# First layer: the product's rows copied from PSUM to SBUF by ScalarE and scaled there in place by VectorE

**Trace summary.** The page is one execution under the profiler, slowest core; times in us unless marked ns, Lnnn a source line. Parts: engine busy times, 40 slices in busy tenths (PEclk is TensorE's granted clock), DMA queues, the critical chain, the costliest instruction groups (busy, mean ns, idle before and its releaser), DMA issues.

```text
span 894.8 us, 22490 instructions
## 1 busy us (share of the span) xinstructions
PE 795.7 (89%) x6665; PEld 651.1 (73%) x6665; DVE 636.8 (71%) x2253; ACT 559.2 (63%) x1232; POOL 502.1 (56%) x697
## 2 busy tenths in 40 slices
PE   2989988999789997888998876799999999999987
PEld 2878877888778885655766653478877887887986
DVE  5668887888888776785778994677768675454663
ACT  0747766776567785655766732467676767666674
POOL 2424887888678766594057777777676322111220
PEclk8989999999999999999999997999999999999999
DMA  9722525052428215687888859766877776534453
GB/s 374 295 71 120 209 105 214 28 215 79 165 66 279 83 36 162 205 261 231 243 233 240 252 173 333 274 201 217 264 258 258 237 240 213 170 113 119 131 174 121
DMA packets 107322, 171.40 MB, mean 192 GB/s; under 512 B 10788, under 2 KB 73828, under 8 KB 105668
## 3 DMA queue, kind: packets, MB, share of 16 engines
q1 hardware_dynamic: 99012, 153.18, 51.1%
q0 software_dynamic: 8192, 16.79, 6.1%
HBM read 134.51 MB, written 29.39 MB: 183 GB/s over the span
## 4 chain that ended last, share of the span: by engine, by line
PE 55%; DVE 14%; POOL 13%; issue 9%; DMA 3%; SPq 3%; ACT 2%; DVEq 1%; ACTq 0%; POOLq 0%
PE ps L1275 11%; PE ps L1173 10%; PE ps L1570 6%; PE ps L795 4%; POOL expert_rows L537 4%; POOL work L1000 4%; PE ps L811 3%; PE ps L1592 3%; PE ps L1265 3%; PE ps L1288 3%; PE ps L1580 2%; DMA adjT<-expert_rows 2%; PE ps L1586 2%; PE ps L783 1%; POOL work L1488 1%
## 5 line engine op out<-in xcount | busy, mean ns | idle before, releaser
L1000 POOL DMA_INDIRECT work<-expert_out,work x128 | 140.3, 1096 | 41.6 <-issue 35.2
L537 POOL DMA_INDIRECT expert_rows<-work x128 | 134.7, 1053 | 44.6 <-issue 28.9
L1570 PE MATMUL ps<-work,adjT 128*128 128x129 f32 x1024 | 131.9, 282 | 9.3 <-DVE work L1373 9.3
L1173 PE MATMUL ps<-adjT,work 128*128 128x512 f32 x256 | 126.5, 619 | 13.6 <-DVE work L1041 13.6
L1275 PE MATMUL ps<-tables,espace 128*128 128x128 f32 x1024 | 132.8, 276 | 3.6 <-ACT tables L1256 2.1
L1570 PEld LDWEIGHTS ps<-work,adjT 128*128 128x128 f32 x1024 | 122.8, 196 | 9.3 <-issue 9.3
L1275 PEld LDWEIGHTS ps<-tables,espace 128*128 128x128 f32 x1024 | 124.3, 192 | 4.5 <-issue 2.7
L1238 POOL TENSOR_SCALAR work<-work 128x1 f32<-128x1 f32 x64 | 16.9, 264 | 150.6 <-DVE espace L1229 92.8
L823 ACT ACTIVATE adjT<-ps,eb 128x512 f32<-128x512 f32 x92 | 58.2, 684 | 56.7 <-PE ps L795 49.1
L1256 ACT ACTIVATE tables<-ps,btab 128x128 f32<-128x128 f32 x256 | 79.4, 366 | 21.7 <-issue 13.2
L1221 DVE TENSOR_TENSOR espace<-espace,ws 128x512 f32<-128x512 f32 x128 | 81.9, 680 | 10.0 <-DMA espace<-in_wr 10.0
(11 more groups left out here) (192 smaller groups left out, 1768.1 us busy)
## 6 DMA issues: line engine op xcount, KB each, us to landing
adjT<-in_adjT SPq DMA_DIRECT2D x65, 512.0 KB, 5.1
espace<-in_wr SPq DMA_DIRECT2D x64, 512.0 KB, 4.3
adjT<-in_adjT SPq DMA_DIRECT2D x7, 4096.0 KB, 14.1
adjT<-expert_rows SPq DMA_DIRECT2D x46, 256.0 KB, 3.2
expert_out<-work SPq DMA_DIRECT2D x46, 256.0 KB, 3.5
work<-espace SPq DMA_DIRECT2D x46, 128.0 KB
expert_rows<-work SPq DMA_DIRECT2D x18, 256.0 KB, 3.3
espace<-s_out_rows SPq DMA_DIRECT2D x8, 512.0 KB, 5.3
```

The costliest lines, as they stand in the source:

```text
L537: G.indirect_dma_start(xs_rows, bass.IndirectOffsetOnAxis(slot[:, ring, k, i:i + 1], 0), zhl[:, ring, i, :], None).then_inc(r_scat[phase(t ...
L1000: G.indirect_dma_start(yg[:, par, i, k, :], None, y_rows[q], bass.IndirectOffsetOnAxis(places[:, par, i, k:k + 1], 0)).then_inc(c_gath[par ...
L1173: mm = M.matmul(agg, xsC[:, par, m], adjT[:, slot_of(t.g), h * HALF:(h + 1) * HALF, m * P:(m + 1) * P], start=(m == 0), stop=(m == TB - 1))
L1570: mm = M.matmul(ps[:, t.s % 2, 0:D + 1], adjT[:, p, i, m * P:(m + 1) * P], xn[:, p * TB + m, :], start=(m == 0), stop=(m == TB - 1))
```

**Timings so far.**

- time, median of 3 runs: 899.76 us (899.19 to 900.97)
- profiled execution: 896.65 us, span 894.8 us
- granted TensorE clock, mean: 0.972
- busy: TensorE matmuls: 795.7 us (89%)
- busy: VectorE: 636.8 us (71%)
- busy: ScalarE: 559.2 us (63%)
- busy: GpSimd: 502.1 us (56%)

**Reference program.**

```python
def _L0_gnn_ref(x, adjacency, epsilon, W1, b1, rms_weight, W2, b2):
    B, N, D, H = (8, 1024, 128, 512)
    def _rmsnorm(h, w, eps=1e-6):
        var = jnp.mean(jnp.square(h), axis=-1, keepdims=True)
        return h * jax.lax.rsqrt(var + eps) * w
    neighbor_sum = jnp.einsum('bnm,bmd->bnd', adjacency, x)
    agg = epsilon * x + neighbor_sum
    h = jnp.einsum('bnd,dh->bnh', agg, W1) + b1
    h = jax.nn.silu(_rmsnorm(h, rms_weight))
    out = jnp.einsum('bnh,hd->bnd', h, W2) + b2
    return out

x = x + _L0_gnn_ref(_layernorm(x), adj, ...)      # the change is here
x = x + _L0_ffn_ref(_layernorm(x), ...)           # 8 experts, top 2
x = x + _L1_gnn_ref(_layernorm(x), adj, ...)
x = x + _L1_ffn_ref(_layernorm(x), ...)           # 16 experts, by route
```

**Modification.** ScalarE, after the sum of squares (whose unused output becomes bf16), copies the bank into one of three SBUF buffers `u`. VectorE scales that buffer in place instead of reading the bank. TensorE's wait for a free bank is on ScalarE's copy of the tile two before (`s_sq`, lag 10) instead of VectorE's scaling (`s_u`, lag 12).

```diff
+UB = 3
@@ buffers
-        u = wa([2, H0])
+        u = wa([UB, H0])
-        junk = wa([H0])
         junk_n = wa([N], BF16)
+        junk = wa([H0], BF16)
@@ VectorE
                 if t := tile(12):
                     dve.wait_ge(s_rms, t.n + 1)
-                    at_least(dve, s_silu, t.n - 1)
-                    V.scalar_tensor_tensor(u[:, t.s % 2], ps[:, 3 + t.s % 2], rsA[:, t.s % 4, 1:2], rmsw[:],
+                    V.scalar_tensor_tensor(u[:, t.n % UB], u[:, t.n % UB], rsA[:, t.s % 4, 1:2], rmsw[:],
                                            ALU.mult, ALU.mult).then_inc(s_u, 1)
@@ ScalarE
                 if t := tile(12):
                     act.wait_ge(s_u, t.n + 1)
                     at_least(act, s_st, t.n - 1)
-                    S.activation(su[:, t.s % 2], u[:, t.s % 2], ACT.Silu).then_inc(s_silu, 1)
+                    S.activation(su[:, t.s % 2], u[:, t.n % UB], ACT.Silu).then_inc(s_silu, 1)
@@
                 if t := tile(10):
                     act.wait_ge(s_h, t.n + 1)
                     at_least(act, s_rms, t.n - 3)
-                    S.activation(junk, ps[:, 3 + t.s % 2], ACT.Square, accum_out=ssA[:, t.s % 4, 0:1]).then_inc(s_sq, 1)
+                    S.activation(junk, ps[:, 3 + t.s % 2], ACT.Square, accum_out=ssA[:, t.s % 4, 0:1])
+                    at_least(act, s_silu, t.n - UB + 1)
+                    S.copy(u[:, t.n % UB], ps[:, 3 + t.s % 2]).then_inc(s_sq, 1)
@@ TensorE
                 if t := tile(10):
                     pe.wait_ge(s_aggc, t.n + 1)
-                    at_least(pe, s_u, t.n - 1)
+                    at_least(pe, s_sq, t.n - 1)
                     bank = ps[:, 3 + t.s % 2]
```

**Forecast.** The prediction took TensorE to bound the first layer. 5 us from the earlier bank release and 1 to 2 us from the scaling out of SBUF made 6 to 7 us, giving 893.5 us, between 887 and 900.5.

**Effect.** Change in run time: +1.1%.

The changed kernel took 909.09 us (908.32 to 912.3), the kernel before 899.48 us measured beside it: a ratio of 1.0111, 95% interval 1.0081 to 1.0141. It is slower by about 9.6 us, and lies outside the range forecast.

The account below looks back on a forecast made before the run.

Parts of the forecast that it names:

- TensorE sets the pace of the layer: First layer, up to about 340 us: TensorE is busy 35 to 39 of every 40 us and sets the pace.
- TensorE's wait for the bank goes, and SiLU takes its place; this is worth 5 us: First layer: 21.9 us in 16 waits before the first product go; the rest returns on SiLU before the transposes; gain 5 us.
- The 0.3 us a step: Transposes could start at about 254.8 instead of 255.09: 0.3 us less, not the wait's mean 1.4 us; sixteen such steps.
- The scaling out of SBUF is quicker, 1 to 2 us on the path: VectorE's scaling reads SBUF instead of the bank; some 16 to 30 of 64 lie on the path, 1 to 2 us.
- the 0.07 taken from another operation: A 512-wide VectorE operation on SBUF takes 680 ns against 750 ns.
- ScalarE's copy fits into its idle time: First layer: copy of about 579 ns a tile, 37 us in all, fits, ScalarE being busy 26 to 30 of 40 us.
- The later row sum does no harm, since the scaling finds its factor ready: Row sum reaches GpSimd 0.6 us later, but the factor is ready at 253.73 for the scaling that began at 256.49.
- The strongest way to the other side: ScalarE falls behind and the time is 905 us: Steps with the routing copy: SiLU and transposed copy up to 0.6 us late in 16 to 32 steps; chance of slower 0.15.

**Why the prediction was wrong.**

The main cause of the loss: with the copy as its source, VectorE's scaling has both its inputs in SBUF (the rows and the norm's weights), and while it runs GpSimd's operations are held up. In much of the layer GpSimd has no slack: from one routing factor to the next it never pauses longer than 0.32 us, so what holds it up makes the group longer (19.26 us before, 20.20 after). This is shown from both sides. In the kernel before, a scaling whose first input was a constant array in SBUF, with no copy added, took 908.85 us beside 898.78, ratio 1.0122; with the same array and the second input in the PSUM bank it took 899.43 us beside 898.98, ratio 0.9996. The routing group took 20.27 us in the first and 19.25 us in the second. GpSimd's 0.57 us operation on a row factor (L1481) took 0.97 us in the changed kernel when begun during a scaling, and its busy time in the first layer rose from 220.1 to 235.9 us for the same work.

The Trainium skill states this in "SBUF — State Buffer", section "Who interferes with whom": two SBUF inputs on VectorE contend with GpSimd's reads of SBUF; with at most one, and outside the modes in which VectorE uses both of its ports, there is no contention. By that rule, the pair of runs agrees: 1.0122 against 0.9996.

Step by step (a routing group is the stretch from one of GpSimd's factors for the routing, made once for four tiles, to the next):

- **TensorE sets the pace of the layer.** This step failed for nearly half of the layer. TensorE is busy most of the time, but seven of the fifteen routing groups go by GpSimd's order: 134.7 us before and 141.5 us after, 6.8 us of the 8.2 us by which the layer grew.
- **TensorE's wait for the bank goes, and SiLU takes its place; this is worth 5 us.** The first half was right: the 21.9 us of waiting before the first product were gone, and TensorE waited 17.7 us for SiLU before the transposes. Besides, 10.1 us of waiting for ScalarE's copy of the transposed sums appeared, which the sum did not have. The size is not borne out. With TensorE's old wait put back into the change the time was 913.34 us, ratio 1.0167 against 1.0111 for the change; but the waits of TensorE were 27.0 us with the old wait and 27.8 us without, its idle time in the layer 33.2 and 32.2 us, and the granted clock 0.95 and 0.98. By estimate from the length of a routing group at full clock (20.32 and 20.19 us) the earlier release was worth some 2 us. The 0.3 us a step were read off a step in which the product, at 254.23, was not held back: by its row (start, duration) the neighbour sum before it ran until 254.36.

```profile
252.36 2.00 PE L1570 MATMUL ps<-work,adjT 128*128 128x129 f32 x16
```

- **The scaling out of SBUF is quicker, 1 to 2 us on the path.** This step failed, and it decided the outcome. The scaling became 0.03 us shorter (0.75 to 0.72), not the 0.07 taken from another operation, and even that is not the source's doing: with the row sum's signal given ahead of the copy the same scaling out of SBUF took 0.75 us. And the source was counted only as a duration on VectorE. What it did to GpSimd beside it was left out. The source put in alone, without a copy, cost 1.2%, about 10 us; with TensorE's wait as before, the change took 913.34 us and the kernel with the copy alone 900.9 us, 12.4 us more, a part of which may be the clock (granted 0.95 and 0.98 in the layer). A term forecast at -1 to -2 us was about +10 us.
- **ScalarE's copy fits into its idle time.** Right, nearly: with the copy alone the kernel took 900.9 us, ratio 1.0028 (1.0002 to 1.0054), some 2 us.
- **The later row sum does no harm, since the scaling finds its factor ready.** The outcome was right: giving the signal ahead of the copy left the ratio at 1.011. But this was the only slack of GpSimd's that was looked at, and the 16.9 us for which GpSimd waits for the row sum lie wholly outside the seven groups that it paces. GpSimd also makes the factor of each routing group, and VectorE waited for that in the kernel before already, 10.1 us over 60 to 340 us (its operation L471 for GpSimd's L528). The wait became 20.3 us. The way that the delay takes to TensorE is read from the trace: a held-up GpSimd operation, the later routing factor, VectorE's next work and ScalarE's copy for TensorE.
- **The strongest way to the other side: ScalarE falls behind and the time is 905 us.** The side was possible, the cause was not this one: all of ScalarE's added work came to some 2 us.

Measured singly, the copy cost about 2 us and the source about 10; both together with TensorE's old wait cost 14.6 us, at a lower clock than the others, and the change as a whole 9.6 us. How much of the difference of 5 us is the earlier release and how much the clock is not settled, as said above.

**What to carry to other kernels.**

When an operand of VectorE moves from PSUM to SBUF, look at its other operand, and at what GpSimd does during the operation: here a second SBUF input cost 1.2% without making VectorE's instruction longer. The sign in a profile is an engine whose count of instructions is unchanged and whose busy time rises (GpSimd, 220 to 236 us); split its durations by what runs beside them. And before a wait is removed from one engine, list the waits that already come from every engine beside it: 10 us of VectorE waiting for GpSimd said that GpSimd's order was on the path. The busy share did not say so (GpSimd 220 of 310 us); the longest pause of the engine between two such waits did (0.32 us).

**What the runs showed of the hardware.**

- Beside a 0.72 us scaling with two SBUF inputs, GpSimd's 0.56 us operation took 0.97 us and its 0.21 us one 0.49 us; beside a scaling with one input in SBUF and one in PSUM both kept their times (0.56 and 0.21 us).
- GpSimd's indirect DMA instruction is held up too: 0.98 us beside a scaling out of the bank, 1.28 us beside one with two SBUF inputs.
- VectorE was not slowed in return: the scaling with the constant array took 0.75 us with either second input, and the changed kernel's took 0.72 us when it began while a GpSimd instruction ran and 0.73 us otherwise.
- Reading the 128x512 f32 operand from SBUF instead of PSUM did not by itself shorten the scaling: it took 0.72 us in the changed kernel (0.75 before), but 0.75 us with the same operands when the row sum's signal came ahead of the copy, and 0.75 us with the constant array.
